# Attention with feed-forward: scores as float32r products of a two-part split, two heads on the row halves of TensorE, and one list of steps per engine

### What does this kernel compute?

```python
xn = layernorm(x)                                   # x: 16 x 1024 x 256, f32
q, k, v = split(xn @ w_qkv.T + b_qkv)               # 16 heads of 16
q, k = rope(q, k)
scores = einsum('bhtd,bhsd->bhts', q, k) / sqrt(16)
scores = where(causal, scores, -inf)
out = einsum('bhts,bhsd->bhtd', softmax(scores), v) @ w_out.T + b_out
# feed-forward on the same xn: a base product plus 8 LoRA experts of rank 8, gated by a softmax
result = xn @ base_w.T + base_b
gating = softmax(xn @ router_w.T + router_b).astype(bfloat16)
lora_out = einsum('bsr,erd,bse->bsd', xn @ lora_A, lora_B, gating)
return x + out + result + 2 * lora_out
```

### What was edited?

- q and k are split into two parts, a float32r rounding and the rest. A head's stack is 3 x 16 = 48 rows of 4 bytes (high with high, high with low, low with high), and two more rows subtract the maximum. Heads 0 and 1 of a pair stand on partitions 0 to 49 and 64 to 113, so that their products use the two row halves of the array and write two neighbouring banks.
- PSUM is three pairs of two banks, shared by all that TensorE fills, and one pair for the value products, one bank for each half of the queries.
- One exponential, one reduction and one causal mask work on two banks: 144 exponentials in place of 288, 160 reductions in place of 293.
- Projections, feed-forward and output products fill whole pairs. The slot tables are replaced by five lists, one per engine, each with its own order, and a string that names the pair that each step fills.

```diff
-PARTS = 3
-STACK = 6 * DH
-EXP_RING, MAX_RING = 3, 3
-PT_RING = 12
+HL = 2
+STACK = 3 * DH
+ROWS64 = 64
+NPAIR = 3
+PT_RING = 6
...
-PROLOGUE = [
-SLOT_TASKS = [
-MAX_COUNTS = (
+ORDER = {
+    "pe": steps("""
...
+    V.1.2 MAX.2.12 E.1.10 MAX.2.13 E.1.11 V.1.3 MAX.2.14 E.1.12
+    PV.1.5 QK.1.2 MAX.2.15 E.1.13 PV.1.6 MAX.2.16 E.1.14 MAX.2.17 E.1.15 MAX.2.18 PV.1.7 E.1.16 MAX.2.19 QK.1.3 MT.0.3 E.1.17 PV.1.8 MAX.3.0 PV.1.9
...
-        qs = [sb(f"qs{g}", [MROWS, QH, T], bf16) for g in range(QUADS)]
+        qs = [sb(f"qs{g}", [P, PAIRS, T]) for g in range(QUADS)]
...
+        pair = [ctx.enter_context(nc.psum_tensor(f"pair{n}", [P, 2, HALF], f32)) for n in range(NPAIR)]
+        pv = ctx.enter_context(nc.psum_tensor("pv", [P, 2, HALF], f32))
...
+            def max_scores(q, m):
...
+                for n, p in enumerate(pairs):
+                    for a in range(2):
+                        rows = slice(ROWS64 * a, ROWS64 * a + STACK)
+                        last = nc.tensor.matmul(bank[:, a, n * w:(n + 1) * w], fr(qs[g][rows, p, i * P:(i + 1) * P]), fr(ks[g][rows, p, key0:key0 + w]),
+                                                start=(n == 0), stop=not diagonal, skip_group_check=True)
+                if diagonal:
+                    for a in range(2):
+                        dst = bank[:, a, 0:len(pairs) * w].rearrange("p (n w) -> p n w", w=w)[:, :, w - P:w]
+                        last = nc.tensor.matmul(dst, identb[:], maskb[:].unsqueeze(1).broadcast_to([P, len(pairs), P]), start=False, stop=True, skip_group_check=True)
...
+            def scores(q, r):
...
+                for at, n, jj, f in todo:
+                    for a in range(2):
+                        rows = slice(ROWS64 * a, ROWS64 * a + MROWS)
+                        last = nc.tensor.matmul(bank[:, a, at:at + HALF - f], fr(ks[g][rows, n, jj * P:(jj + 1) * P]), fr(qs[g][rows, n, t0 + f:t0 + HALF]),
+                                                start=True, stop=True, skip_group_check=True)
...
+            def exps(q, r):
+                act.wait_ge(*done("pe", "E", q, r))
...
+                nc.scalar.activation(pt_of(q, r)[:], bank_of("E", q, r)[:], ACT.Exp, scale=SCORE_SCALE).then_inc(signal["act", "E"], 1)
...
+            def reduce_scores(q, m):
...
+                src = bank_of("MAX", q, m)[:, :, 0:len(pairs) * w].rearrange("p a (n w) -> p a n w", w=w)
+                nc.vector.tensor_reduce(pmax[:, :, pairs[0]:pairs[-1] + 1, i, c], src, AX, ALU.max).then_inc(signal["dve", "MAX"], 1)
```

More of the change, by code:

```diff
@@ L66 @@
[L66 to L87, removed]
@@ L161 @@
[L161 to L179, removed]
-            else:
-                yield kind, b, idx
-        return
-    banks = list(range(first, first + (MAX_COUNTS[s] if s < ALL_SLOTS else 0)))
-    if s < ALL_SLOTS:
-        for a in range(2):
-            yield "score", 0, a
-            if banks:
-                yield "MAX", 0, banks.pop(0)
-    yield "pv", 0, 0
-    if s % NREG in PV_AT and banks:
-        yield "MAX", 0, banks.pop(0)
-    for kind, b, idx in tasks:
-        if kind in DRAINER:
-            for _ in range(len(banks) if kind == "MT" else min(1, len(banks))):
-                yield "MAX", 0, banks.pop(0)
-        yield kind, b, idx
-    for m in banks:
-        yield "MAX", 0, m
@@ L230 @@
-assert all(OPERATION[step] < OPERATION["T", 1, 0] for step in OPERATIONS if step[0] in ("QK", "V", "F") and step[1] == 0)
-assert all(ORDER["gates", 0, 0] < ORDER["V", 1, i] for i in range(BLK)) and all(ORDER["norm", 0, c] < ORDER["stats", 1, d] for c in range(4) for d in range(4))
-def turn(kind, b, idx):
-    return sum(1 for (k, *_), n in ORDER.items() if k == kind and n <= ORDER[kind, b, idx])
-def product_turn(b, u):
-    units = sorted((v for v in ORDER if v[0] == "rotated" and v[1:] not in ON_VECTOR["products"]), key=ORDER.get)
-    return units.index(("rotated", b, u)) + 1
@@ L245, in attention_ffn_block @@
-def attention_ffn_block(nc, x_in, wqk_in, bqk_in, wv_in, bvb_in, br_in, base_in, wout_in, lora_in, bo_in, bb_in, cos_in, sin_in, ones_in, out):
-    f32, bf16, u32 = mybir.dt.float32, mybir.dt.bfloat16, mybir.dt.uint32
+NPV = len(PV_UNITS)
+DIAGONAL = [r for r, (kind, half, j, _) in enumerate(REGIONS) if j >= 4 * half]
+PV_OF = [next(u for u, unit in enumerate(PV_UNITS) if r in unit[3]) for r in range(NREG)]
+PV_FIRST = [0, next(u for u, unit in enumerate(PV_UNITS) if unit[0] == 1)]
+PV_LAST = [PV_FIRST[1] - 1, NPV - 1]
@@ new lines, with piece_of @@
+E_FIRST = [0, PV_UNITS[PV_FIRST[1]][3][0]]
+MAXES = []
+for _i in range(BLK):
+    for _c, _key0, _w in [(0, 0, min(_i + 1, HBLK) * P)] + ([(1, HALF, (_i - HBLK + 1) * P)] if _i >= HBLK else []):
+        MAXES += [(_i, _c, _key0, _w, p) for p in ([(0, 1)] if _w <= HALF // 2 else [(0,), (1,)])]
+NMAX = len(MAXES)
+NMAX0 = sum(1 for m in MAXES if m[0] < HBLK)
+PIECES = [(0, (0,)), (0, (1,))] + [(q, (0, 1)) for q in range(1, NQ)]
+def piece_of(q, half):
+    return next(p for p, (pq, halves) in enumerate(PIECES) if pq == q and half in halves)
@@ new lines, in engine_of, with attention_ffn_block @@
+def engine_of(*step):
+    return next(e for e in ("act", "dve", "pool", "sp") if (e, step) in PLACE)
+FILLS = [s for s in ORDER["pe"] if s[0] in ("T", "QK", "V", "VB", "GT", "F", "MAX", "MT", "E", "O", "SS")]
+assert len(FILLS) == len(PAIR)
+PAIR_OF = {s: int(PAIR[n]) for n, s in enumerate(FILLS)}
+BEFORE = {s: next((t for t in FILLS[:n][::-1] if PAIR_OF[t] == PAIR_OF[s]), None) for n, s in enumerate(FILLS)}
+def attention_ffn_block(nc, x_in, wqk_in, bqk_in, wv_in, bvb_in, br_in, base_in, wout_in, lora_in, bo_in, bb_in, cos_in, sin_in, out):
+    f32, f32r, bf16 = mybir.dt.float32, mybir.dt.float32r, mybir.dt.bfloat16
@@ L250, in attention_ffn_block @@
     out_blocks = out.rearrange("b (n p) d -> b p n d", p=P)
-    parts_dram = [nc.dram_tensor(f"parts{b}_dram", (GROUPS, 2, GH, PARTS, DH, T), bf16, kind="Internal").ap() for b in range(B)]
+    parts_dram = [nc.dram_tensor(f"parts{b}_dram", (GROUPS, 2, GH, HL, DH, T), f32, kind="Internal").ap() for b in range(B)]
     rsum_dram = nc.dram_tensor("rsum_dram", (2, QH, HALF), f32, kind="Internal").ap()
@@ L498, in left_over @@
[L498 to L506 removed]
+            sig, _ = made("SC", b, hh)
+            ops.tensor_tensor(oc[:, hh, :], oc[:, hh, :], sc[:, :], ALU.mult).then_inc(sig, 1)
@@ L548, in max_rows @@
+                dst = parts_dram[b][hg].rearrange("q h s (d e) t -> s (q h) d e t", e=2)[part][:, :, :, half * HALF:(half + 1) * HALF]
+                sp.dma_start(dst, rot_of(b, u)[:, :, 1 - part, :]).then_inc((hi_landed, lo_landed)[part][unit_of(b, u)], 16)
             def max_rows(p):
-                q, halves, _ = PIECES[p]
+                q, halves = PIECES[p]
                 g = q % QUADS
-                sp.wait_ge(mrow_ready, p + 1)
-                for c in range(PARTS):
-                    row = qs[g][STACK + c:STACK + c + 1, :, halves[0] * HALF:(halves[-1] + 1) * HALF]
-                    sp.dma_start(row, piece_tiles(p)[1][:, c, :]).then_inc(rows_landed[g], 16)
@@ L556, in half_out @@
-            def half_out(b, g, half):
-                q = b * QUADS + g
+                sp.wait_ge(*made("MT", 0, p))
+                n = PAIRS * HBLK * len(halves)
+                for c in range(HL):
+                    for a in range(2):
+                        row, rows = ROWS64 * a + STACK + c, mrow[p % 2][a * n:(a + 1) * n, c, :]
+                        if len(halves) == 2:
+                            sp.dma_start(qs[g][row:row + 1, :, :], rows).then_inc(rows_landed[p], 16)
+                        else:
+                            for k in range(PAIRS):
+                                sp.dma_start(qs[g][row:row + 1, k, halves[0] * HALF:(halves[0] + 1) * HALF], rows[k * HBLK:(k + 1) * HBLK, :]).then_inc(rows_landed[p], 16)
@@ new lines, in weights, with ones_rows @@
+            def weights(n):
+                dst, src = ((bvb, bvb_in), (br[:], br_in), (bo[:], bo_in), (bb, bb_in), (base[:], base_in), (lora[:], lora_in), (wout[:], wout_in))[n]
+                sp.dma_start(dst, src).then_inc(weights_landed, 16)
+            def ones_rows(g):
+                sp.wait_ge(ones_ready, 1)
+                for a in range(2):
+                    row = ROWS64 * a + STACK
+                    sp.dma_start(ks[g][row:row + HL, :, :].rearrange("o p (h t) -> o (p h) t", t=HALF),
+                                 ones.unsqueeze(1).broadcast_to([HL, 2 * PAIRS, HALF])).then_inc(ones_landed, 16)
@@ L648, in _ @@
+            for i in range(2):
+                sp.wait_ge(last_added, i + 1)
+                rows = slice(HBLK + 2 * i, HBLK + 2 * i + 2)
+                sp.dma_start(out_blocks[B - 1][:, rows, :], x[B - 1][:, rows, :]).then_inc(stored, 16)
+            sp.wait_ge(stored, 16 * (2 * B - 1 + 2))
+            sp.wait_ge(rsum_landed, 16 * LASTQ)
+            for n in range(B * UNITS - ROTS, B * UNITS):
+                sp.wait_ge(hi_landed[n], 16)
```

(150 more changed lines are left out.)

1221 lines of the change are left out of this document (502 added, 719 removed), and 21 rows, old and new, of tables (MAX_COUNTS, PROLOGUE, SLOT_TASKS).

### What did one profiled run look like?

One profiled execution on the slowest core, in us unless ns is written; L12 is line 12 of the kernel. 1 busy time (PEld: TensorE's weight loads), 2 busy tenths in 40 slices (PEclk: granted clock), 3 DMA queues, 4 the chain that ended last, 5 costly groups with the idle time before them and its releaser, 6 DMA issues.

```text
span 377.8 us, 6414 instructions; the slowest of 8 cores (369.9 to 377.8 us)
## 1 busy us (share of the span) xinstructions
PE 339.8 (90%) x2207; PEld 170.8 (45%) x2207; DVE 270.3 (72%) x506; ACT 192.5 (51%) x376; POOL 132.8 (35%) x256
## 2 busy tenths in 40 slices
PE   4995779788948999999997998879999999999997
PEld 4464333336526454544432434322655544454364
DVE  4794898998845878977995897656787789642213
ACT  2131114372315774755674885564364577657940
POOL 4220344585021463576256622301340033144130
PEclk9886858998997999999998999996999999999999
DMA  7976235022290065041751093886501100210103
GB/s 187 287 189 163 64 60 109 7 80 50 56 148 16 3 111 93 25 143 29 111 89 30 14 151 81 216 121 128 107 10 44 44 4 10 78 33 8 39 0 114
DMA packets 25320, 30.72 MB, mean 81 GB/s; under 512 B 4580, under 2 KB 17212, under 8 KB 25276
## 3 DMA queue, kind: packets, MB, share of 16 engines
q1 hardware_dynamic: 25288, 30.31, 37.0%
HBM read 19.65 MB, written 8.50 MB: 75 GB/s over the span
## 4 chain that ended last, share of the span: by engine, by line
PE 64%; DMA 12%; DVE 11%; SPq 6%; issue 3%; POOL 2%; ACT 1%; ACTq 0%; DVEq 0%
PE pv_ps L802 15%; PE exp_ps L777 13%; PE max_ps L744 9%; PE max_ps L675 5%; DVE pmax L1078 5%; DMA rsum_dram<-su_inv 4%; DMA qs<-parts_dram 4%; PE misc L744 3%; PE max_ps L719 3%; SPq L544 3%; PE max_ps L706 2%; PE max_ps L746 2%; PE max_ps L682 2%; DMA sc<-rsum_dram 1%; DVE rot L1023 1%
## 5 line engine op out<-in xcount | busy, mean ns | idle before, releaser
L956 ACT ACTIVATE pt<-exp_ps 128x512 f32<-128x512 f32 x276 | 149.8, 598 | 96.8 <-PE exp_ps L777 96.0
L1078 DVE TENSOR_REDUCE pmax<-max_ps 128x1 f32<-128x512 f32 (+3 forms) x218 | 134.1, 652 | 35.3 <-PE max_ps L746 26.8
L777 PE MATMUL exp_ps<-qs,ks 99*128 99x512 bf16 (+3 forms) x368 | 101.1, 335 | 2.9 <-DMA qs<-mrow 1.7
L1228 POOL TENSOR_SCALAR_AFFINE_SELECT pt<-pt 128x256 f32<-128x256 f32 (+1 forms) x160 | 57.7, 367 | 124.1 <-ACT pt L956 120.7
L744 PE MATMUL max_ps<-ks,qs 96*128 96x512 bf16 (+3 forms) x277 | 85.8, 345 | 16.7 <-DMA qs<-parts_dram 12.6
L802 PE MATMUL pv_ps<-pt,v_aug 128*17 128x512 f32 (+3 forms) x768 | 79.7, 502 | 3.2 <-POOL pt L1228 2.6
L777 PEld LDWEIGHTS exp_ps<-qs,ks 99*128 99x128 bf16 x368 | 32.9, 100 | 47.8 <-ACT pt L956 18.2
L1078 DVE TENSOR_REDUCE pmax<-misc 128x1 f32<-128x512 f32 (+3 forms) x75 | 49.0, 653 | 5.7 <-PE misc L744 4.3
L744 PEld LDWEIGHTS max_ps<-ks,qs 96*128 96x128 bf16 x277 | 28.0, 102 | 53.0 <-issue 14.9
L746 PE MATMUL max_ps<-maskb,identb 128*128 128x128 bf16 x185 | 37.5, 229 | 0.0
L802 PEld LDWEIGHTS pv_ps<-pt,v_aug 128*17 128x17 f32 x768 | 15.6, 96 | 33.5 <-issue 24.4
(11 more groups left out here) (151 smaller groups left out, 355.2 us busy)
## 6 DMA issues: line engine op xcount, KB each, us to landing
parts_dram<-parts SPq DMA_DIRECT2D x24, 256.0 KB, 3.1
ks<-parts_dram SPq DMA_DIRECT2D x42, 128.0 KB, 4.7
qs<-parts_dram SPq DMA_DIRECT2D x7, 384.0 KB, 9.1
x<-x_in_dram SPq DMA_DIRECT2D x8, 256.0 KB, 9.1
qs<-parts_dram SPq DMA_DIRECT2D x7, 256.0 KB, 6.4
oc<-oev SPq DMA_DIRECT2D x56, 32.0 KB, 2.1
sc<-rsum_dram SPq DMA_DIRECT2D x14, 128.0 KB
out_dram<-x SPq DMA_DIRECT2D x6, 256.0 KB, 2.3
```

The lines of the kernel that those rows point to most:

```text
L777: last = nc.tensor.matmul(ps[:, at:at + w], ks[g][0:MROWS, h, jj * P:(jj + 1) * P], qs[g][0:MROWS, h, t0 + f:t0 + HALF], start=True, stop= ...
L956: nc.scalar.activation(pt[n % PT_RING][:], all_banks[EXP_BANK[n]][:], ACT.Exp, scale=SCORE_SCALE).then_inc(exped, 1)
L1078: nc.vector.tensor_reduce(pmax[:, heads[0]:heads[-1] + 1, i, c], bank_of(OPERATION["MAX", 0, n])[:, 0:len(heads) * w].rearrange("p (h w) - ...
L1228: nc.gpsimd.affine_select(out=blocks, in_=blocks, compare_op=ALU.is_ge, fill=0.0, base=0, pattern=[[0, n], [1, P]], channel_multiplier=-1) ...
```

### How long did it take before?

| | before |
|---|---|
| time, median of 3 runs | 378.16 us |
| profiled execution, slowest core: span | 377.8 us |
| spans of the 8 cores | 369.9 to 377.8 us |
| TensorE busy | 339.8 us (90%), 2207 matmul records |
| VectorE busy | 270.3 us (72%), 506 |
| ScalarE busy | 192.5 us (51%), 376 |
| GpSimd busy | 132.8 us (35%), 256 |
| chain that ended last | PE 64%, DMA 12%, DVE 11%, SyncE's queue 6%, no wait shown 3% |
| mean granted TensorE clock by core | 0.931 to 0.959 |

### Faster or slower?

The edit cost 8.9% of the run time.

The changed kernel takes 410.87 us (408.93 to 412.28 over 4 runs) against 378.12 us: a ratio of 1.089, 95% interval 1.083 to 1.096. It is 9% slower, where 328 us was forecast. In some executions one die gets a lower clock and the time is some per cent longer; every time from here on is of executions without that.

The account below looks back on a forecast made before the run. TensorE was taken to set the pace before; after the change it alone would need 378 - 63 = 315 us, but VectorE's 255 us of work plus 16, 25 and 30 us idle gave 326, taken as 328 us, range 300 to 362.

Parts of the forecast that it names:

- What bounds the kernel before: Middle stretches: TensorE sets the pace, busy 44 to 50 us of each 50; score products are 127 us together.
- the sum of VectorE's 255 us of work and 71 us of idle time: VectorE, whole kernel: 255 us of work plus 16 idle early, some 25 in the last quad, 30 of stalls: 326 us.
- TensorE alone would come to 315 us: TensorE, whole kernel: 378 less 63 us saved on score products gives 315 us if TensorE alone counted.
- The term for stalls: VectorE: 30 us of stalls, since three pairs of banks serve everything and a value unit holds TensorE for 1 us.
- the 276 that were counted: ScalarE: 144 exponentials in place of 276, so it stays below the 326 us.
- the 63 us: Score products: 63 us of TensorE work go if float32r streams as fast as bf16 and the halves overlap.
- two records per product at f32's pace: Rival on score products: float32r costs what f32 does, 259 us for 127, kernel about 480 us; chance 0.05.
- The second: Rival on score products: one f32-pace record each, TensorE's sum unchanged, plus the shared ring's stalls, 360 to 385 us; chance 0.15.

### Why was the prediction wrong?

The change computes attention scores as float32r products, two heads at once on the two row halves of the array, drains two banks with one instruction, and shares three pairs of PSUM banks among all work, in an order of its own for each engine.

**What bounds the kernel before: right.** It was said that TensorE sets the pace, busy 44 to 50 of each 50 us, and that score products are 127 us of that.

**The main cause of the measured outcome is the new structure: three shared pairs of banks, drained two banks at a time, and the new order.** With the score products put back to bf16 on the whole array, and all else as changed, the kernel took 415.2 us against 378.1, 37 us more. Some 5 of these are that run's own filling of empty rows at the start; 32 to 37 us are the structure's. Halves and float32r together give back 4 us at most.

**The step that failed: the sum of VectorE's 255 us of work and 71 us of idle time, in it 30 us of stalls for the shared pairs.** It was said that TensorE alone would come to 315 us and VectorE, with 16 us idle at the start, 25 at the end and 30 of stalls, to 326. VectorE's work came out below what was forecast, 246 us for 255. But it was idle for 164 us of 410.6 and not for 71, waiting for pairs that TensorE had yet to fill (40 us for one kind of score product alone) while TensorE was idle for 54 us. The term for stalls was too small by some 90 us. VectorE was not what set the time either: cutting 97 us from its work took 5 to 9 us off. An engine's own work plus a guess at its idle time is no bound when it has to wait for each pair. (ScalarE had 288 exponentials before, not the 276 that were counted; nothing hangs on it.)

**"If it streams a column as fast as bf16, and the halves overlap, 63 us of TensorE work go": both conditions held, the 63 us did not come.** Inside a run of half products, two float32r products of 512 columns at once take 0.24 us, where two bf16 ones took 0.44 us before. What the sum left out is the way in and out: the first pair of a run takes 0.34 us, and the last one 0.08 to 0.10 us more than one in the middle. There are 158 runs, and a pair that stands alone between two masks takes 0.44 us, no less than before. At full clock 31 to 47 of the 63 us are left (an estimate, 158 times 0.10 us for the way in and up to as much for the way out), and TensorE's busy time rose, from 340 to 354 us, as more of it fell at half clock (41 us before, 75 after, on the middle core) and in short runs.

With bf16 on the same halves, which goes in without the 0.10 us, the kernel took 389.3 us: float32r in place of bf16 costs 21.6 us of the 410.9. The two rivals, two records per product at f32's pace (given 0.05) or one (0.15), were both wrong on the rate. The second forecast 360 to 385 us with TensorE's sum unchanged; that the sum came out much the same has other reasons.

Of what the structure's cost consists, the runs show this much:

- The drains matter though neither engine is full. With reductions and exponentials cut short, the kernel took 387.0 us, 24 us less; the same cut under whole-array bf16 gave 18 us. Short drains and bf16 on the halves add up (367.0 us with both), as they would in a loop in which a pair is filled, drained for 1.0 to 1.1 us, and only then filled again; that loop was not isolated.
- With one bank fewer, still drained one by one, the kernel before loses about 7.5 us a core.
- The loss lies where side work (projections, feed-forward, output products) shares the pairs: of 31 us on the middle core, 24 are lost in the second to the fifth quad of heads, and none in the sixth and seventh (65.2 us against 66.2), where there is no such work. One projection fills a pair for 3.7 us and holds it 2.7 us more. Short drains of scores took only 2 us off the second quad, which had lost 10.6; so it is not their length that costs there. Another order and another choice of pairs took 5 us off it with TensorE's steps there unchanged. That it is the side steps' holds and places was not isolated by a run of its own.
- TensorE's products waited 9.8 us for the maximum rows at the borders of quads. The order that cut this to 4.2 us shortened the sixth and seventh quad by 7 us, and lost 8 us in the third to the fifth, where it made TensorE wait 4.5 us in one place for the output products' scales. In all it took 408.4 us.
- How the 37 us divide between coarser pairs and the order is not settled. Whether the kernel before would gain from short drains too was not tried, so the 18 us are not a clean share of the 37.

**The clock: not in the prediction.** The mean granted clock fell from about 0.95 to 0.89, and TensorE did 75 us of its busy time at half clock instead of 41, which is up to 17 us of time (an estimate, half of the difference). The structure loses its 32 to 37 us without that: whole-array bf16 in the same order had 0.94, 42 us at half clock, and took 415.2 us. Unused products at the borders also brought 0.94, and 411.1 us, but they are 20 us of work themselves. What the half clock costs the changed kernel by itself was not isolated. The Trainium skill, in TensorE: Matmul & The Clock Gate, section HAM oscillation, has idle gaps of TensorE take its clock down; the filled borders agree (0.89 to 0.94). But with 54 us of idle time of TensorE in both (middle core), the whole-array products had 0.94 and the half-array ones 0.89, so here gaps alone do not explain it.

### What carries over to other kernels?

Price a product type from a row or a short trial before a whole restructuring is built on its rate, and price it with what stands before and behind it: a pair of half-array products took 0.24 us among its like and 0.44 us, the old price, alone between whole-array products. When engines hand the same few buffers to and fro, do not read a drain's worth from its engine's busy share: 60% and 42% hid that the length of the drains was worth 24 us. One instruction over two banks saves overhead on the drain (133 reductions of 0.15 us), and pays with a buffer that is twice as coarse; how much that costs by itself, no run here shows.

### What did the runs show of the hardware?

- Two products of 48 to 50 rows on the two row halves, 512 columns each, until the next step starts, at full clock: 0.24 us between half products, with float32r as with bf16. Behind a whole-array step the first pair takes 0.34 us with float32r and 0.24 us with bf16; ahead of a whole-array step the last one takes 0.08 to 0.10 us more with either. That float32r's longer weight load (below) is what the first pair waits for fits these numbers and was not isolated.
- Weight loads of float32r, 128 columns, take 209 to 226 ns in the mean, those of bf16 98 to 104 ns, on halves and on the whole array alike:

```profile
L661 PEld LDWEIGHTS pair<-qs,ks 50*128 50x128 bf16 x384 | 16.6, 100 | 85.3 <-issue 30.3
L634 PEld LDWEIGHTS pair<-ks,qs 48*128 48x128 bf16 x384 | 17.4, 98 | 75.7 <-DVE pmax L906 21.9
```

(the kernel with bf16 on the halves; the changed kernel's row stands above, with 226; f32 weights of 128 columns take 205 ns there). The Trainium skill, TensorE: Matmul & The Clock Gate, section Weight-path perf modes, says that the fast weight load is on for 128 weights when the input is not FP32; these rows agree, with float32r on the slow side.

- With the same order of steps, the mean granted clock was 0.89 with score products on row halves, float32r or bf16, and 0.94 with bf16 on the whole array. In the changed kernel it was half from 183 to 192 us, around a border where TensorE stood still for 3.8 us up to 185.6 us.
